# A state-space block with an MLP on eight cores: mod vectors and decay rates computed by wide streams in the head

### What does this kernel compute?

```python
mod = (silu(c) @ wmod).reshape(1, 6, 1, -1)          # c is (1, 512), wmod is (512, 6 * 512)
sa, ca, ga, sb, cb, gb = mod[:, 0], ..., mod[:, 5]   # ga and gb: at least 0.25 in size, sign kept
h = layernorm(x) * (1 + ca) + sa                     # x is (1, 2048, 512)
x_t, z_t, b_t, c_t, a_log = split(h @ W_in.T)        # 32 heads, 64 wide, 64 states
decay = exp(-exp(a_log))
states = states * decay + x_t[..., None] * b_t       # step by step over the tokens
y = einsum(states, c_t) + x_t * D
y = layernorm(y * silu(z_t)) * gamma + beta
x = x + ga * (y @ W_out.T)
h = layernorm(x) * (1 + cb) + sb
x = x + gb * (gelu(h @ proj1.T + b1) @ proj2.T + b2)
```

### What does the change do?

The condition vector is laid into column 0 of a 32-column tile that is zero elsewhere (`cc_wide`). With it as the weights, SA and CA are streamed 512 (CA: twice 256) columns at a time, each of the four contraction tiles into a column group of 32 of its own; the partial rows are copied out of PSUM and eight one-column products with ones add them up by columns. The decay rates go the same way: `w_dec` is the weights, h_raw streams 384 columns, the four partial sums are copied (`a_parts`), and three products with `fold`, four identities on top of each other, add them up, already transposed; exp then comes after the sum. In the queue w_dec comes after CA; the third mod vector GA and the B piece of block 2 are requested before the wait for the sums of the rates, and the other pieces of block 2 each when theirs of block 0 is split, after the sums are sent. ScalarE and GpSimd split B of block 0 before the rows of h; ScalarE casts B of block 1 before it waits for the picked sums; in each pair the decay's exp comes after the copy of y_hi. The second low parts of h go to GpSimd.

```diff
-        ea = sb("ea", [P, CH])
+        ea = sb("ea", [CH, P])
+        cc_wide = sb("cc_wide", [P, KT, HEADS])
+        fold = sb("fold", [P, HEADS])
...
+        mod_rows = t_row
+        a_parts = gate_b[:, 0:ROWS]
...
+            def load_second(piece):
+                block_split(sp, 0, (piece,))
+                part = slice(piece * E, (piece + 1) * E)
+                sp.dma_start(w_raw[0][:, part], w_blocks[2, :, part]).then_inc(raw_pieces[piece], 16)
...
             for v in (SA, CA):
-                if v == CA:
-                    sp.dma_start(w_dec[:], w_decay).then_inc(dec_loaded, 16)
                 for k in range(KT):
                     sp.dma_start(w_mod_sb[v][:, k, :], w_mod[v, :, k, :]).then_inc(wmod_first[v * KT + k], 16)
+            sp.dma_start(w_dec[:], w_decay).then_inc(dec_loaded, 16)
...
             load_out_weights(1)
+            load_mod(GA)
+            load_second(B_)
             sp.wait_ge(scan_step, 1)
...
             load_cums(1)
-            block_split(sp, 0)
-            load_block(2)
-            load_mod(GA)
+            for piece in (X_, C_, Z_):
+                load_second(piece)
...
-            hT_low(0, 0, slice(0, ROWS))
-            for piece in range(4):
+            split_low(0, B_)
+            for k in (0, 1):
+                hT_low(k, k, slice(0, ROWS))
+            for piece in (X_, C_, Z_):
                 split_low(0, piece)
...
+            act.wait_ge(mod_psum, 2)
+            nc.scalar.copy(mod_rows[:, 1, HALVES[1]], ps[6][:, HALVES[1]]).then_inc(row_act_ready, 1)
+            split_high(0, B_)
             for k in HIGH_ORDER[:2]:
                 hT_high(k, k, k, 0, slice(0, ROWS))
-            split_high(0, B_)
+            split_high(0, X_)
             for k in HIGH_ORDER[2:]:
                 hT_high(k, k, k, 0, slice(0, ROWS))
-            split_high(0, X_)
             act.wait_ge(a_psum, 1)
-            nc.scalar.activation(ea[:], ps[6][:, 0:CH], ACT.Exp).then_inc(ea_ready, 1)
+            nc.scalar.copy(a_parts, ps[6][:, 0:ROWS]).then_inc(aparts_ready, 1)
             split_high(0, C_)
+            act.wait_ge(rates_psum, 1)
+            nc.scalar.activation(ea[:], ps[7][0:CH, 0:P], ACT.Exp).then_inc(ea_ready, 1)
             split_high(0, Z_)
...
+            split_high(1, 0)
             act.wait_ge(pick_psum, 1)
...
             c_columns(0)
-            split_high(1, 0)
             split_high(1, 1)
...
-                    decay(nxt)
                 act.wait_ge(y_ready, cur + 1)
...
                 nc.scalar.copy(y_hi[i][:], y_raw[i][:]).then_inc(yhi_ready, 1)
+                if nxt is not None:
+                    decay(nxt)
...
+            dve.wait_ge(mod_psum, 1)
+            nc.vector.tensor_copy(mod_rows[:, 0, :], ps[4][:]).then_inc(row_dve_ready, 1)
             dve.wait_ge(mod_psum, 2)
-            nc.vector.tensor_copy(mod_col[:, 0, :], ps[4][:, 0:KT]).then_inc(modcol_ready, 1)
-            nc.vector.tensor_scalar(mod_col[:, 1, :], ps[4][:, KT:2 * KT], 1.0, None, ALU.add).then_inc(modcol_ready, 1)
+            nc.vector.tensor_copy(mod_rows[:, 1, HALVES[0]], ps[5][:, HALVES[0]]).then_inc(row_dve_ready, 1)
+            dve.wait_ge(modcol_psum, 1)
+            nc.vector.tensor_copy(mod_col[:, 0, :], ps[7][:, P:P + KT]).then_inc(modcol_ready, 1)
+            dve.wait_ge(modcol_psum, 2)
+            nc.vector.tensor_scalar(mod_col[:, 1, :], ps[7][:, P + KT:P + 2 * KT], 1.0, None, ALU.add)\
+                .then_inc(modcol_ready, 1)
...
-            def mod_columns(v, k):
+            def mod_row(v, k):
 
                 pe.wait_ge(wmod_first[v * KT + k], 16)
-                for m in range(KT):
-                    ins = nc.tensor.matmul(ps[4][:, v * KT + m:v * KT + m + 1], lhsT=w_mod_sb[v][:, k, m * P:(m + 1) * P],
-                                           rhs=cc[:, 3, k:k + 1], start=v + k + m == 0, stop=True, skip_group_check=True)
+                for bank, part in ((ps[4], slice(0, E)),) if v == SA else ((ps[5], HALVES[0]), (ps[6], HALVES[1])):
+                    ins = nc.tensor.matmul(bank[k * HEADS:(k + 1) * HEADS, part], lhsT=cc_wide[:, k, :],
+                                           rhs=w_mod_sb[v][:, k, part], start=True, stop=True, skip_group_check=True)
                 if k == KT - 1:
                     ins.then_inc(mod_psum, 1)
+
+            def mod_columns(v):
+
+                pe.wait_ge(row_dve_ready, v + 1)
+                since(pe, modcol_ready, v)
+                for m in range(KT):
+                    if v == CA and m == KT // 2:
+                        pe.wait_ge(row_act_ready, 1)
+                    ins = nc.tensor.matmul(ps[7][:, P + v * KT + m:P + v * KT + m + 1],
+                                           lhsT=mod_rows[:, v, m * P:(m + 1) * P], rhs=ones[:, 0:1],
+                                           start=True, stop=True, skip_group_check=True)
+                ins.then_inc(modcol_psum, 1)
...
-            for k in range(KT):
-                mod_columns(CA, k)
-            keep_warm(WARM_COLUMNS, ps[7])
+            mod_row(CA, 0)
+            mod_columns(SA)
+            for k in range(1, KT):
+                mod_row(CA, k)
+            mod_columns(CA)
+            keep_warm(WARM_COLUMNS, ps[5])
 
             pe.wait_ge(dec_loaded, 16)
             for k in range(KT):
                 h_raw_made(pe, k)
-                for c in range(RC):
-                    ins = nc.tensor.matmul(ps[6][:, c * HEADS:(c + 1) * HEADS], lhsT=h_raw[:, k, c * P:(c + 1) * P],
-                                           rhs=w_dec[:, k, :], start=k + c == 0, stop=k == KT - 1,
-                                           skip_group_check=True)
+                ins = nc.tensor.matmul(ps[6][k * HEADS:(k + 1) * HEADS, 0:ROWS], lhsT=w_dec[:, k, :],
+                                       rhs=h_raw[:, k, :], start=True, stop=True, skip_group_check=True)
             ins.then_inc(a_psum, 1)
...
-                pe.wait_ge(ea_ready, 1)
-                nc.tensor.transpose(ps[7][0:CH, 0:P], ea[:], ident[:]).then_inc(ea_psum, 1)
+                pe.wait_ge(aparts_ready, 1)
+                pe.wait_ge(pick_made, 2)
+                for c in range(RC):
+                    ins = nc.tensor.matmul(ps[7][c * HEADS:(c + 1) * HEADS, 0:P], lhsT=fold[:],
+                                           rhs=a_parts[:, c * P:(c + 1) * P], start=True, stop=True,
+                                           skip_group_check=True)
+                ins.then_inc(rates_psum, 1)
```

More of the change, by code:

```diff
@@ L168, in adaln_block @@
         wmod_loaded = [sem(f"wmod_loaded{i}") for i in range(2)]
-        raw_first = [sem(f"raw_first{k}") for k in range(KT)]
+        raw_pieces = [sem(f"raw_pieces{k}") for k in range(KT)]
         raw_loaded = [sem(f"raw_loaded{i}") for i in range(2)]
@@ L178, in adaln_block @@
         modsum_step = sem("modsum_step")
-        pick_made, pick_psum, ea_psum = sem("pick_made"), sem("pick_psum"), sem("ea_psum")
+        pick_made, pick_psum, rates_psum = sem("pick_made"), sem("pick_psum"), sem("rates_psum")
+        row_dve_ready, row_act_ready, modcol_psum = sem("row_dve_ready"), sem("row_act_ready"), sem("modcol_psum")
         dve_chain, e_chain = sem("dve_chain"), sem("e_chain")
@@ L185, in adaln_block @@
         hlo_ready, hlo_pool = sem("hlo_ready"), sem("hlo_pool")
-        a_psum, ea_ready, scan_step = sem("a_psum"), sem("ea_ready"), sem("scan_step")
+        a_psum, aparts_ready, ea_ready, scan_step = \
+            sem("a_psum"), sem("aparts_ready"), sem("ea_ready"), sem("scan_step")
         wend_arg, wend_ready = sem("wend_arg"), sem("wend_ready")
@@ L247, in raw_here @@
         def raw_here(eng, m, piece):
-            if m == 0:
-                eng.wait_ge(raw_first[piece], 16)
+            if m in (0, 2):
+                eng.wait_ge(raw_pieces[piece], loads(m))
             elif m < PAIRS:
-                eng.wait_ge(raw_loaded[m % 2], 16 * ((m + 1) // 2))
+                eng.wait_ge(raw_loaded[m % 2], 16 * (m // 2 + (1 if m % 2 else -1)))
             else:
@@ L305, in h_low_made @@
             if n < KT:
-                eng.wait_ge(*((hlo_pool, 1) if k == 0 else (hlo_ready, k)))
+                eng.wait_ge(*((hlo_pool, k + 1) if k < 2 else (hlo_ready, k - 1)))
             else:
-                eng.wait_ge(*((hlo_pool, k - 1 + 1) if k >= 2 else (hlo_ready, KT - 1 + k + 1)))
+                eng.wait_ge(*((hlo_pool, 2 + k - 1) if k >= 2 else (hlo_ready, 2 + k + 1)))
         block = ctx.enter_context(nc.Block())
@@ L370, in _ @@
             for v in (SA, CA):
-                if v == CA:
-                    sp.dma_start(w_dec[:], w_decay).then_inc(dec_loaded, 16)
                 for k in range(KT):
                     sp.dma_start(w_mod_sb[v][:, k, :], w_mod[v, :, k, :]).then_inc(wmod_first[v * KT + k], 16)
+            sp.dma_start(w_dec[:], w_decay).then_inc(dec_loaded, 16)
             for k in range(KT):
                 part = slice(k * E, (k + 1) * E)
```

(63 more changed lines are left out.)

### What did one profiled run look like?

How to read it: one execution, slowest core, us unless ns; L and a number is a source line. 1 busy time by engine, 2 the same in 40 slices (tenths; PEclk the granted TensorE clock), 3 DMA queues, 4 the chain that set the end, 5 groups by cost and what they waited for, 6 DMA issues and landing times.

```text
span 292.1 us, 6218 instructions; the slowest of 8 cores (286.7 to 292.1 us)
## 1 busy us (share of the span) xinstructions
PE 276.4 (95%) x2097; PEld 248.8 (85%) x2097; DVE 221.4 (76%) x450; ACT 151.1 (52%) x332; POOL 169.6 (58%) x156
## 2 busy tenths in 40 slices
PE   7999999799999999999999999999999979999991
PEld 7899998598898898988988988989977968997970
DVE  5408389788998888898888799978986965675643
ACT  4404355465655556646745645566473257675520
POOL 6005369539659569578587596495787425535130
PEclk9855799799999999999999999999998699999998
DMA  6990286980553992734675425458415102566002
GB/s 145 245 343 37 16 246 239 203 267 26 203 153 67 162 345 73 215 113 105 190 250 139 165 81 191 162 135 126 128 67 145 40 34 61 163 202 151 1 3 79
DMA packets 14820, 41.75 MB, mean 143 GB/s; under 512 B 1792, under 2 KB 6080, under 8 KB 12352
## 3 DMA queue, kind: packets, MB, share of 16 engines
q1 hardware_dynamic: 14784, 41.30, 50.4%
HBM read 40.74 MB, written 0.56 MB: 141 GB/s over the span
## 4 chain that ended last, share of the span: by engine, by line
PE 81%; DVE 10%; issue 3%; DMA 2%; ACT 2%; SPq 0%; DVEq 0%; ACTq 0%
PE bank L1162 16%; PE bank L1164 14%; PE bank L1163 14%; PE bank L1322 3%; PE bank L1177 3%; PE bank L1395 3%; PE bank L1388 3%; PE bank L1514 2%; PE bank L1389 2%; PE bank L1342 2%; PE bank L1509 2%; PE bank L1511 2%; PE bank L1359 2%; PE bank L1335 2%; DMA xin<-x_dram 2%
## 5 line engine op out<-in xcount | busy, mean ns | idle before, releaser
L464 POOL TENSOR_TENSOR w_lo<-w_raw,w_hi 128x512 fp32r<-128x512 f32 x84 | 120.9, 1453 | 31.2 <-ACT w_hi L548 28.5
L1162 PE MATMUL bank<-hT_hi,w_hi 128*128 128x256 f32 x312 | 92.8, 297 | 0.0
L1164 PE MATMUL bank<-hT_hi,w_lo 128*128 128x256 f32 x312 | 88.4, 283 | 0.0
L1163 PE MATMUL bank<-hT_lo,w_hi 128*128 128x256 f32 x312 | 88.4, 283 | 0.0
L1162 PEld LDWEIGHTS bank<-hT_hi,w_hi 128*128 128x128 f32 x312 | 59.9, 192 | 5.0 <-issue 2.6
L548 ACT CAST w_hi<-w_raw 128x512 fp32r<-128x512 f32 x96 | 58.3, 620 | 5.9 <-DMA w_raw<-w_blocks_dram 4.3
L1163 PEld LDWEIGHTS bank<-hT_lo,w_hi 128*128 128x128 f32 x312 | 59.8, 192 | 0.6
L1164 PEld LDWEIGHTS bank<-hT_hi,w_lo 128*128 128x128 f32 x312 | 59.6, 191 | 0.0
L480 POOL TENSOR_TENSOR c_dec<-cT,e_cum 128x256 f32<-128x256 f32 x16 | 12.0, 749 | 44.3 <-ACT cT L622 40.6
L1014 DVE TENSOR_TENSOR y_lo<-y_raw,y_hi 128x256 fp32r<-128x256 f32 x16 | 19.3, 1205 | 12.7 <-ACT y_hi L688 12.7
L936 DVE SCALAR_TENSOR_TENSOR wb_sum<-o_raw,col,wb_sum 128x512 f32<-128x512 f32 x16 | 20.6, 1290 | 0.5
(11 more groups left out here) (188 smaller groups left out, 599.0 us busy)
## 6 DMA issues: line engine op xcount, KB each, us to landing
w_raw<-w_blocks_dram SPq DMA_DIRECT2D x15, 1024.0 KB, 6.4
w_raw<-w_blocks_dram SPq DMA_DIRECT2D x16, 512.0 KB, 4.7
o_raw<-w_out_dram SPq DMA_DIRECT2D x16, 256.0 KB, 4.1
w_mod_sb<-w_mod_dram SPq DMA_DIRECT2D x4, 1024.0 KB, 9.2
cum_b<-cum_rows_scratch SPq DMA_DIRECT2D x30, 128.0 KB, 7.6
w_mod_sb<-w_mod_dram SPq DMA_DIRECT2D x8, 256.0 KB, 9.0
w_raw<-w_blocks_dram SPq DMA_DIRECT2D x4, 256.0 KB, 9.6
xin<-x_dram SPq DMA_DIRECT2D x3, 256.0 KB, 5.5
```

The source lines that it names most:

```text
L464: nc.gpsimd.tensor_tensor(w_lo[m % 2][:, part], w_raw[m % 2][:, part], w_hi[m % 2][:, part].bitcast(F32), ALU.subtract).then_inc(wlo_pool, 1)
L1162: nc.tensor.matmul(bank, lhsT=hi_l, rhs=hi_r, start=start, stop=False)
L1163: nc.tensor.matmul(bank, lhsT=hi_l, rhs=lo_r, start=False, stop=False)
L1164: return nc.tensor.matmul(bank, lhsT=lo_l, rhs=hi_r, start=False, stop=stop)
```

### How long did it take before?

| | |
|---|---|
| time, median of 3 runs | 293.36 us (292.84 to 295.77) |
| profiled execution, its own time | 293.98 us |
| span of its slowest core, shown here | 292.1 us (others 286.7 to 291.2) |
| TensorE busy | 276.4 us, 95% of the span |
| VectorE busy | 221.4 us, 76% |
| GpSimd busy | 169.6 us, 58% |
| ScalarE busy | 151.1 us, 52% |
| TensorE's granted clock, mean of that core | 0.943 |
| DMA | 41.75 MB, mean 143 GB/s |
| chain that ended last | TensorE 81%, VectorE 10%, DMA 2%, ScalarE 2% |

### Faster or slower?

The edit saved 3.2% of the run time.

The changed kernel takes 284.11 us (median of 4 runs, 283.43 to 286.47) against 293.6 us before (4 runs): ratio 0.9675, 95% interval 0.9638 to 0.9712. The prediction was 286.8 us, range 283.2 to 290.6.

A forecast was written before the change was run, and what follows sets the result against it. The prediction took TensorE at half clock to bound the head, not loads, then GpSimd's low parts, with TensorE full from 60 us. Gains of 4.5 + 1.5 + 0.5, about 6.5 us, gave 286.8 us, range 283.2 to 290.6.

The forecast's parts named there:

- The shorter head: Head, TensorE's chain of waits at half clock: streaming the weights starts block 0's projection about 4.5 us earlier.
- the mod columns: Head: mod columns ready near 20.7 instead of 22.7 us.
- block 0's first projection: End of the head: starts near 24.5 instead of 29.05 us, a gain of about 4.5 us.
- the last streams: Head, after the scale pieces land near 17 us: the last stream takes 1.7 us at half clock.
- the summing products: Head, before the mod columns: eight products that add the partial rows, about 1.5 us.
- The clock's gain behind the projection: Projections B and X: about 24 products at 0.12 instead of 0.21 us, another 1 to 2 us, counted as 1.5.
- its wait of 2.76 us for y_hi: First step, TensorE's wait: may shrink by 0 to 2 us, counted as 0.5 us.
- the moved cast: ScalarE's cast, moved ahead: its lateness left GpSimd idle 6.46 us before block 1's first low part.
- the earlier block 2: Loads: block 2's first piece is asked for in the head; no separate size given.
- the way to a slower kernel: Queue: 1.25 MB ahead makes cumulative rows over 4 us later, stalling step 0; 296 us; slower by over 1%: chance 0.04.
- the forecast of 6.5 us: Whole kernel: total gain, 4.5 + 1.5 + 0.5, about 6.5 us.

### Why was the prediction right, and which term was mis-sized?

**The main causes.** The 9.5 us have two sources, and the runs separate them. ScalarE's cast of block 1's B piece, moved ahead of a wait, is worth about 4 us: alone in the kernel before it gave 289.44 against 293.9 us, 4.5 less, and taken back from the changed kernel it cost 3.9 us (288.05 against 284.11). The rest of the change is worth 5.3 to 5.6 us (289.44 to 284.11, or 293.6 to 288.05). It shortens the head, and what shortens the head is in the main the TensorE clock: from 13 to 33 us it was 0.50 to 0.57 on the eight cores before and 0.91 to 1.00 after. Of these 5.3 to 5.6 us the streams of the mod vectors gave 2.6 and those of the decay rates 1.7, each put back alone. If the two add up, 1.0 to 1.3 us are left that were not tried by themselves; the new order of the splits is in them.

**The shorter head: the times were right, the reason only half.** The prediction put the mod columns near 20.7 us and block 0's first projection near 24.5; they came at 20.82 and 24.27. The first is in part luck: it counted 1.7 us for the last streams, which took 2.46, and 1.5 us for the summing products, which took 1.04. It argued that streams replace many small products by less work. Where the clock stays up, however, the small products are as quick: with the old head and the early cast alone, a core whose clock held until 17.8 us reached the first step at 35.53 us, and one whose clock fell in the 13th microsecond at 40.55. With the one-column mod products put back the kernel took 286.71 us, and with the twelve decay products put back 285.81; in the latter the two cores that kept the clock longest had spans of 280.5 and 279.9 us, as with the streams, the other six 282.5 to 283.7. What the streams buy is a clock that is up for most of the head on every core, and the slowest of eight cores sets the time: it fell on three of the eight for three to four microseconds, where the kernel before had it at 0.50 for 17 us or more on every core.

Why the clock falls when it does, and what the streams do that keeps it up, stays open. The Trainium skill, page "TensorE: Matmul & The Clock Gate", section "What's actually happening", says that the clock is set by how busy the engine has been recently. In these traces the recorded busy share alone does not tell it: 11.00 of 11.00 us busy went with 0.50 in the old head, 9.27 of 11.00 with 1.00 under the streams. Nor do pauses ahead of the fall: with the old head and the early cast one core showed no idle time at all from 8 to 24 us, and its clock fell at 14.8.

**The clock's gain behind the projection did not add up.** The prediction counted 1 to 2 us more because block 0's first two projections would run at the full clock. They do, but the second then waits for GpSimd's low part and begins at 27.24 us. The first projection began 4.6 us earlier than before (24.27 against 28.87 us) and the first step 5.1 us (35.42 against 40.55), so only half a microsecond was added between them, not 1.5.

**The first step was the mis-sized term.** The prediction allowed its wait of 2.76 us for y_hi, the high part of the first pair's output, to shrink by 0 to 2 us and counted half a microsecond. The wait shrank by 2.6, and with what follows from it 3.9 to 4.5 us were there. The prediction saw that ScalarE's late cast kept GpSimd idle for 6.46 us, and named the moved cast, but it took the effect to be data ready earlier. The effect is a collision: of the four decay arguments ahead of y_hi on VectorE, three took 1.37 to 1.39 us and one 0.89 beside GpSimd's work, and 0.34 without. With the cast early, GpSimd is done before the last three of them and pauses. That saves VectorE 2.6 us (4.79 to 2.17). Nor does the clock fall after the wait: in the 7 us around it TensorE worked 6.83 us at 1.00, where it had 4.24 at 0.77. The Trainium skill, page "SBUF — State Buffer", section "SBUF: two separate sides", calls the port pair of the two engines an exclusive lock, held for a whole instruction, which a VectorE instruction with two SBUF inputs also needs. The trace agrees: each of the four slow arguments ended 0.1 to 0.2 us behind the end of one GpSimd instruction, 1.37 to 1.39 us long beside a low part of 1.3 to 1.75 and 0.89 beside a product of 0.74.

**Early requests: no gain, and no harm.** The prediction gave the earlier block 2 a share of the first step's gain, and made it the way to a slower kernel, through cumulative rows that land late. With the requests put back late the kernel took 284.47 us, the same. The rows were asked for at 30.58 us, 3 us earlier than before, and VectorE used them at 41.25 without a wait. In the kernel before, early data may even have hurt: the two cores whose block 2 came latest had the shortest spans, as GpSimd paused there and left VectorE alone.

In sum the forecast of 6.5 us fell 3 us short: the head gave 5.3 to 5.6 for 6, the first step 3.9 to 4.5 for 0.5. The measured 284.11 us still lies inside the range of 283.2 to 290.6, 0.9 us from its lower end; the width of the range allowed for that, not the account of the first step.

### What carries over to other kernels?

Look at the granted clock before counting instructions: a stretch of one-column products that shows TensorE full can run at half clock, and a form of the same work that keeps the clock up is worth more than its saved products. When a VectorE instruction takes four times its usual time, look at what GpSimd does in that moment; moving one early cast of another engine, so that GpSimd's work ends before, can be worth much: here about 4 of the 9.5 us. On several cores, compare the cores of one execution: those that differ by chance can point to the cause without another run.

### What did the runs show of the hardware that was not expected?

- One VectorE instruction of 128x128 took 0.34 us alone, up to 1.40 us beside GpSimd's subtractions of 128x512 and 0.89 beside a shorter product of 0.74, and on the slowest core of the kernel before each ended just behind them. All eight kernels and all cores show both times.
- Column groups do run side by side: on two cores of the changed kernel the six 256-column streams of three pieces, each in a column group of its own, took 1.08 us together. One after another, at the 0.87 us of a full 512-column product, their 1,536 columns would take 2.6 us (estimate), 2.4 times as long. The Trainium skill, page "TensorE: Matmul & The Clock Gate", section "Measured speedup vs the span model", states 2.38 for three column tiles. The trace agrees on these two cores. On the other six the same twelve records took 1.32 to 2.46 us; what held them there was not tried.
- The moment at which the clock falls varies by core in one execution: with the same old head it fell in the 13th microsecond on one core and in the 18th on another, and 5 us of the span went with it (287.4 against 282.5 us).
